# A relative position bias table written 16 times a head, read back in four loads ahead of the small loads

**Trace summary.** One profiled execution on the slowest core, in us unless ns is written; L12 is line 12 of the kernel. 1 busy time (PEld: TensorE's weight loads), 2 busy tenths in 40 slices (PEclk: granted clock), 3 DMA queues, 4 the chain that ended last, 5 costly groups with the idle time before them and its releaser, 6 DMA issues.

```text
span 305.5 us, 12028 instructions
## 1 busy us (share of the span) xinstructions
PE 276.8 (91%) x4744; PEld 232.4 (76%) x4744; DVE 233.3 (76%) x663; ACT 197.9 (65%) x425; POOL 105.4 (35%) x170
## 2 busy tenths in 40 slices
PE   8995897999999998999899999999999798989893
PEld 8974786797878787977797789768886677867671
DVE  0648486888788979897979797979797987475873
ACT  2775574576657666766667665757674947698654
POOL 4005221533343325232532344243424233112535
PEclk9999999999999999999999999999999999999999
DMA  6960038000100010001000100010000001521311
GB/s 216 176 159 2 2 111 231 22 2 19 46 1 0 17 43 2 0 17 43 0 0 17 43 0 0 17 43 0 0 17 17 2 2 41 205 107 45 136 48 53
DMA packets 18441, 14.53 MB, mean 48 GB/s; under 512 B 5640, under 2 KB 15920, under 8 KB 18416
## 3 DMA queue, kind: packets, MB, share of 16 engines
q1 hardware_dynamic: 17008, 13.25, 15.0%
q10 hardware_dynamic: 1280, 0.75, 1.1%
q0 software_dynamic: 128, 0.20, 0.2%
HBM read 8.94 MB, written 1.57 MB: 34 GB/s over the span
## 4 chain that ended last, share of the span: by engine, by line
PE 62%; issue 11%; DVE 10%; DMA 6%; ACT 4%; POOL 4%; SPq 1%; DVEq 0%; ACTq 0%; POOLq 0%
PE TR L1248 9%; PE AV L1018 7%; PE AV L1019 5%; PE AV L1020 5%; PE G L1092 4%; PE G L1026 4%; PE AV L1221 3%; PE SC L1071 3%; PE TR L1283 3%; PE TR L1026 3%; DMA rel_scratch<-rel 3%; DMA wsel<-w 2%; PE SC L1295 2%; PE G L1103 2%; DVE mx L695 2%
## 5 line engine op out<-in xcount | busy, mean ns | idle before, releaser
L574 POOL TENSOR_TENSOR p<-s,rc 128x512 f32<-128x512 f32 x32 | 33.4, 1045 | 41.6 <-DVE rc L677 41.6
L321 ACT ACTIVATE Y<-AV 128x512 f32<-128x512 f32 x48 | 28.6, 598 | 20.3 <-PE AV L1020 19.1
L1248 PE MATMUL TR<-wo,at 128*64 128x128 f32 x512 | 31.8, 276 | 2.9 <-issue 2.2
L598 POOL TENSOR_TENSOR rs<-ve,half 128x1 f32<-128x1 f32 x16 | 8.8, 552 | 68.0 <-DVE ve L841 68.0
L1248 PEld LDWEIGHTS TR<-wo,at 128*64 128x64 f32 x512 | 27.8, 137 | 5.7 <-issue 3.5
L565 POOL TENSOR_TENSOR kbd<-ktb,headmask 128x256 f32<-128x256 f32 x32 | 19.0, 616 | 32.7 <-DVE s L700 32.7
L1018 PE MATMUL AV<-xhi,whi 128*128 128x256 f32 x96 | 29.9, 312 | 0.1
L401 ACT ACTIVATE pt<-TR 128x512 f32<-128x512 f32 x32 | 17.5, 595 | 17.8 <-PE TR L1026 17.8
L1019 PE MATMUL AV<-xlo,whi 128*128 128x256 f32 x96 | 26.8, 280 | 0.0
L1020 PE MATMUL AV<-xhi,wlo 128*128 128x256 f32 x96 | 26.8, 279 | 0.0
L326 ACT ACTIVATE V<-AV 128x512 f32<-128x512 f32 x23 | 13.7, 597 | 13.5 <-PE AV L1020 12.8
(11 more groups left out here) (195 smaller groups left out, 752.4 us busy)
## 6 DMA issues: line engine op xcount, KB each, us to landing
wsel<-w SPq DMA_DIRECT2D x14, 257.0 KB, 2.5
xt_in<-in_xT SPq DMA_DIRECT2D x7, 192.0 KB, 2.4
ctxt<-in_ctxT SPq DMA_DIRECT2D x8, 128.0 KB, 2.3
xk<-in_x SPq DMA_DIRECT2D x8, 128.0 KB, 2.2
w<-in_W SPq DMA_DIRECT2D x1, 1024.0 KB
wsel<-in_W2T SPq DMA_DIRECT2D x1, 1024.0 KB
out_x<-x SPq DMA_DIRECT2D x16, 64.0 KB, 1.5
w<-in_Wq SPq DMA_DIRECT2D x2, 256.0 KB, 4.1
```

Source lines behind the costliest of these rows:

```text
L321: A(Y[:, :, u, :], y_bank(u).rearrange("p (a t) -> p a t", a=2), ACT.Copy).then_inc(s["y_sb"], 1)
L574: pl.tensor_tensor(p1[:, js, :, :].rearrange("p j b k -> p (j b) k"), s1[:, js, :, :].rearrange("p j b k -> p (j b) k"), rc1[:, js, :].rea ...
L1248: last = mm(TR[b * S:(b + 1) * S, 0, 0:D], at[:, j // 4, j % 4, b, :], wo[:, 4 * (j // 4 ^ b) + j % 4, :], start=(j == 0), stop=(j == J - 1))
```

**Starting point.**

| what | before |
|---|---|
| median of 3 runs | 309.71 us (309.39 to 311.49) |
| profiled execution | 307.29 us, span 305.5 us |
| PE busy | 276.8 us (91%) |
| DVE busy | 233.3 us (76%) |
| ACT busy | 197.9 us (65%) |
| POOL busy | 105.4 us (35%) |
| chain that ended last | PE 62%, issue 11%, DVE 10%, DMA 6%; DMA rel_scratch<-rel 3% |
| granted TensorE clock | 9 tenths or more in all 40 slices |
| xwq, a small load issued at 6.75 us: issue to landing | 4.1 us |

**Reference program.**

```python
values = rel_bias_table[buckets]                 # buckets[q, k] depends on k - q alone
position_bias = jnp.transpose(values, (2, 0, 1))[None]
scores = jnp.einsum('bhqd,bhkd->bhqk', q, k)
scores = scores + position_bias
weights = jax.nn.softmax(scores, axis=-1)
```

**Patch.** The scratch holds QB = 16 copies of each head's row where it held S = 64: the store repeats each of the 128 partitions of `rel` twice and not eight times (127 KB, was 508 KB). The one load of 64 query rows becomes four of 16 rows, each starting 16 elements earlier in the row. The wait for the store and the four loads stand ahead of nine of the small loads and of `ident` on SyncE's queue; the one load stood behind them.

```diff
+QB = 16
...
-        scratch = nc.dram_tensor("rel_scratch", (H, S, NREL), F32).ap()
+        scratch = nc.dram_tensor("rel_scratch", (H, QB, NREL), F32).ap()
...
             load_ctx(0)
+            sp.wait_ge(s["c_relst"], 16)
+            for g in range(S // QB):
+                sp.dma_start(bias[g * QB:(g + 1) * QB, :, :, :].rearrange("p j a k -> p (j a) k"),
+                             bass.AP(scratch.tensor, S - 1 - g * QB, [[NREL - 1, QB], [QB * NREL, H], [1, S]])
+                             ).then_inc(s["c_bias"], 16)
             for dst, name in ((xbk, "xbk"), (headmask, "headmask"), (xwq, "xWqT"), (xwo, "xWoT"), (xbq, "xbq"),
                               (w0flag, "w0flag")):
                 sp.dma_start(dst[:, :], din[name]).then_inc(s["c_small"], 16)
...
             sp.dma_start(ident[:, :], din["ident"]).then_inc(s["c_ident"], 16)
-            sp.wait_ge(s["c_relst"], 16)
-            sp.dma_start(bias[0:S, :, :, :].rearrange("p j a k -> p (j a) k"),
-                         bass.AP(scratch.tensor, S - 1, [[NREL - 1, S], [S * NREL, H], [1, S]])
-                         ).then_inc(s["c_bias"], 16)
             load_xt(1)
...
-            act.dma_start(scratch.rearrange("h (r i) n -> (h r) i n", i=S // RB),
-                          rel[:, :].unsqueeze(1).broadcast_to([P, S // RB, NREL])).then_inc(s["c_relst"], 16)
+            act.dma_start(scratch.rearrange("h (r i) n -> (h r) i n", i=QB // RB),
+                          rel[:, :].unsqueeze(1).broadcast_to([P, QB // RB, NREL])).then_inc(s["c_relst"], 16)
...
-            act.wait_ge(s["c_bias"], 16)
+            act.wait_ge(s["c_bias"], 16 * (S // QB))
```

**Estimate beforehand.** The prediction took TensorE to bound the pipeline after the opening: 309.71 us plus 0.4 us of slip past the slack gave about 310.1 us. It predicted 310.0 us, range 308.6 to 311.4.

**Outcome.** Slower: a run takes 1.7% more time than it did.

The changed kernel takes 315.28 us (median of 4 runs, 314.49 to 316.8) against 309.67 us for the kernel before: ratio 1.0171, 95% interval 1.011 to 1.0231. It is slower by 5.6 us, outside the predicted range. The profiled execution took 316.8 us, span 315.0 us. In the experiments the kernel before was run again beside them (median 309.77 us, 19 runs), and ratios leave out runs over 1.5% above the fastest of their kernel, which the medians and ranges keep.

The account below looks back on a forecast made before the run.

Parts of the forecast that it names:

- The bias is worth at most 0.9 us: Opening, ScalarE: it waited only 0.91 us for the bias, so the first softmax starts at most 0.9 us sooner.
- The small loads wait for the store, and the key product for them: SyncE's queue: store lands near 11.6 us, last small load near 20.5; TensorE's key product slips by about 1.4 us.
- 0.4 us passes the slack: TensorE, tile 1 scores to tile 0 transposes: of the key product's 1.4 us slip, some 0.4 us delays the transposes.
- What the opening loses is carried to the end: After the opening: TensorE bounds the pipeline, so what the opening loses or wins, forecast as 0.4 us lost, stays.
- The strongest way to the other side, the store home by 10.3 us: Opening: store lands by 10.3 us, small loads precede the key product's need, softmax keeps its 0.9 us; 308.9 us total.

**Why the prediction was wrong: the small loads came home at 24.4 us, not at 20.5.**

**Main cause.** The change puts the wait for the bias store, and the bias loads, ahead of nine small loads on SyncE's queue, and TensorE's first key product waits for all of them on one semaphore, though it reads only its weights and the context rows, both loaded ahead of that wait. It ran at 24.49 us instead of 19.06, the granted clock fell while TensorE stood idle, and the first transposes of tile 0 came 5.86 us later; medians 315.28 against 309.67 us. With the wait and the bias loads put back behind the small loads, and all else of the change kept, the kernel took 307.59 us. With nothing changed but that order, bias table and single load as before, it took 315.48 us. With the changed order kept, and the key product made to wait for three loads instead of eleven (the weights of the key and value products, and the bias vector of the copy behind it), it took 308.01 us.

Point by point:

- *The bias is worth at most 0.9 us.* Right. With the loads put back, ScalarE's copy of the bias no longer waited, and the first bias addition came 18.71 - 5.98 = 12.73 us after the copy of the bias values out of PSUM, against 20.91 - 7.27 = 13.64 us before: 0.91 us. (Each execution starts its opening up to 1.3 us apart, so I count from that copy.)
- *The small loads wait for the store, and the key product for them.* The right mechanism; its size was the step that failed. I put the last landing at 20.5 us and it was 24.44. The store landed at 12.64 us, not 11.6 (+1.0): with a quarter of the bytes it took 6.28 us and not the 4 I had given it (+2.3), and only an issue 1.2 us earlier (6.35 against 7.58 in the kernel before) hid half of that. From there to the end of the bias loads it was 1.85 us, not 2.0 (-0.15). The nine loads then took 20.72 - 14.49 = 6.2 us to issue, not 5.2 (+1.0), one of them, of 2 KB, 1.97 us alone; over the five executions with the changed order it was 5.1 to 6.2 us. The last landed 3.7 us after its issue ended, not 1.7 (+2.0). Sum +3.9 us. So two landings were priced too low, the store's by 2.3 us and the last load's by 2.0. The second was a guess where the trace of the kernel before had rows: xbo, 128 copies of one row, had taken 6.3 us there, beside the large weights, and so had a load of 0.5 KB. With all later loads held until it was home, it still took 3.5 us.
- *0.4 us passes the slack.* Its size is wrong with the landing; the slack was nearly right. With the gap filled so that the clock stayed up, tile 0's first normalise followed the key product by 5.63 us, and in the kernel before by 25.98 - 19.06 = 6.92: a slack of 1.3 us, where the prediction used 1.0. The key product slipped 5.43 us and not 1.4, and 5.43 - 1.3 is 4.1 us, not 0.4.
- *The clock was in no term.* A step left out. In a gap of 5.3 us the clock fell to 1.2 GHz, and with the gap filled with unused matmuls it did not; the stretch from the key product to the first normalise then took 5.63 us and not 7.34. So 1.7 us of the loss is the clock's, and 4.1 + 1.7 = 5.8 us is what the opening lost in these traces. No run has a gap of the 1.4 us that I forecast; in the run where the later loads were held back, a gap of 2.65 us was already followed by 0.50 from 24 to 26 us. The Trainium skill, "TensorE: Matmul & The Clock Gate", section "What's actually happening", says that "the default state is throttled, and activity releases the throttle"; the trace agrees, with 0.50 granted from 22 to 28 us after an idle stretch and 0.92 from 28 to 30 us after dense products.
- *What the opening loses is carried to the end.* Right. The context load of the second pair was issued 5.86 us later (47.39 against 41.53 us), and none of it came back.
- *The strongest way to the other side, the store home by 10.3 us.* It didn't happen; the earliest landing of the five executions with the changed order was 10.9 us, and even there the last small load was home only near 21.5 us, where the key product had run at 19.06 in the kernel before. With the store home 0.6 us sooner still, it would by estimate have come some 1.8 us too late: under the one shared wait this way held no gain. (Its sum was also 0.1 us off: 309.71 - 0.9 is 308.8.)

A second fall of the clock separates the profiled executions by 3.2 us more: from the context load of the second pair to the next took 34.28 us after and 31.12 us before. It isn't what makes the change slower: with the loads put back the same stretch took 34.17 us, with a clock of 0.50 from 50 to 54 us, and the kernel still took 307.59 us. The profiled execution of before had escaped it: its mean granted clock was 0.998, and those of 19 other runs of that kernel lay between 0.972 and 0.994, which fits its 307.29 us beside a median of 309.67 us.

That the early wait holds every later load is plain from the trace, where SyncE's queue is empty for 7.1 us. The Trainium skill, "DMA: Bandwidth & Descriptors", section "Anatomy of one DMA — SWDGE (gpsimd) path", says it of a DMA issued from GpSimd: "any semaphore wait happens on the issuing sequencer before dispatch". On SyncE's queue the trace agrees, with these 7.1 us.

Left open: why the store's landing varies from 3.6 to 6.3 us between executions, and why single tiny loads take 1.0 to 2.0 us to issue. Neither was tried apart.

**What to carry to other kernels.**

A wait on a queue that issues in order is paid by every load behind it: before moving one forward, list what stands behind it, and who waits for the last of those. A semaphore shared by eleven loads makes the first reader wait for the slowest of them; with three of them counted apart for the first reader, the same order took 308.01 us, no more than the kernel before. When a slip opens a gap on TensorE, price the work behind the gap at the lower clock too: here that was 1.7 us on top of 5.3 us of idling.

**What the runs showed that I had not expected.**

- A quarter of the bytes did not make the store a quarter as long: 127 KB took 6.28 us where 508 KB took 8.11 us, and 3.6 to 6.3 us over the executions with the small table (508 KB: 7.8 and 8.1 us). It is issued while the large weights are under way.
- A 64 KB load that copies one row to 128 partitions (xbo) took 3.5 us with nothing behind it; a plain 64 KB load (ident) took 1.7 us in the same execution.
- TensorE stood idle 2.49 us near 55 us, while the feed-forward weights came in, and ran at 0.50 of its clock from 56 to 62 us; the kernel before stood 2.21 us at the same place and kept its clock. The five other traces have a gap of 2.45 to 2.67 us there, and all of them show 0.50 behind it. That the length of the gap decides is not shown; with and without the fall, the stretch between the two context loads took 32.7 to 34.3 us and 31.1 us.
